# L1 attention: context read from its kept transpose, value bias added to the residual on GpSimd, batches written out

**Trace summary.** The page is one execution under the profiler, slowest core; times in us unless marked ns, Lnnn a source line. Parts: engine busy times, 40 slices in busy tenths (PEclk is TensorE's granted clock), DMA queues, the critical chain, the costliest instruction groups (busy, mean ns, idle before and its releaser), DMA issues. The chain is left out here.

```text
span 2930.9 us, 48991 instructions
## 1 busy us (share of the span) xinstructions
PE 2434.5 (83%) x18522; PEld 1697.5 (58%) x18594; DVE 1634.2 (56%) x4551; ACT 1257.8 (43%) x2498; POOL 567.7 (19%) x682
## 2 busy tenths in 40 slices
PE   5999999599898998988999996999988454888462
PEld 2777777477777777776665662455545222566341
DVE  4999999445445454447555653444443794444401
ACT  3767666345554455535332321333333452443130
POOL 2444444000000000002000004222121113210324
PEclk9999999799999999999999995999999555999576
DMA  2000000200000000010000000000000002000122
GB/s 80 4 3 3 2 3 1 96 1 0 0 0 0 0 0 0 0 48 13 1 1 0 0 1 11 2 1 2 2 2 2 1 0 65 2 2 2 42 63 68
DMA packets 36031, 38.23 MB, mean 13 GB/s; under 512 B 5488, under 2 KB 29872, under 8 KB 35248
## 3 DMA queue, kind: packets, MB, share of 16 engines
q1 hardware_dynamic: 28160, 23.34, 2.5%
q10 hardware_dynamic: 5680, 8.75, 0.9%
q0 software_dynamic: 2048, 4.20, 0.5%
HBM read 27.88 MB, written 8.39 MB: 12 GB/s over the span
## 5 line engine op out<-in xcount | busy, mean ns | idle before, releaser
L133 POOL TENSOR_TENSOR f_rstd<-f_var,minus_half 128x1 f32<-128x1 f32 (+1 forms) x136 | 79.2, 600 | 1042.8 <-DVE f_var L115 817.2
L1574 DVE TENSOR_REDUCE a_low<-a_s 128x4 f32<-128x820 f32 x128 | 129.4, 1011 | 250.5 <-PE a_s L1294 250.5
L755 DVE SCALAR_TENSOR_TENSOR f_hh<-f_ps,f_bu,f_hg 128x256 f32<-128x256 f32 x256 | 111.3, 479 | 166.6 <-ACT f_hg L639 166.6
L639 ACT ACTIVATE f_hg<-f_ps,f_bg 128x256 f32<-128x256 f32 x256 | 106.9, 471 | 206.8 <-PE f_ps L581 206.7
L1049 ACT ACTIVATE f_silu<-f_up 128x512 f32<-128x512 f32 x128 | 76.5, 597 | 237.0 <-PE f_up L997 236.8
L1125 DVE TENSOR_TENSOR f_hid<-f_silu,f_up 128x512 f32<-128x512 f32 x128 | 87.8, 687 | 116.6 <-ACT f_silu L1049 109.5
L590 PE MATMUL f_ps<-f_hh,f_wd 128*128 128x256 f32 x512 | 133.0, 382 | 16.4 <-DVE f_hh L755 16.4
L996 PE MATMUL f_up<-f_xt,f1w_w 128*128 128x512 f32 x256 | 135.3, 611 | 8.9 <-DVE f_hid L1125 8.7
L1006 PEld LDWEIGHTS f_y<-f1w_w,f_hid 128*128 128x128 f32 x1024 | 123.1, 192 | 26.8 <-issue 26.8
L581 PE MATMUL f_ps<-f_sl_all,f_wg 128*128 128x256 f32 x512 | 133.0, 382 | 5.8 <-ACT f_t_all L635 5.8
L997 PE MATMUL f_up<-f_xt,f1w_w 128*128 128x512 f32 x256 | 133.3, 603 | 0.0
(11 more groups left out here) (448 smaller groups left out, 6007.9 us busy)
## 6 DMA issues: line engine op xcount, KB each, us to landing
f1w_w<-in_L_ffn_W ACTq DMA_DIRECT2D x3, 1024.0 KB, 8.2
a_c<-in_ctx SPq DMA_DIRECT2D x64, 38.5 KB
f_wg<-in_L_ffn_Wg SPq DMA_DIRECT2D x1, 2048.0 KB, 9.3
f_wu<-in_L_ffn_Wu SPq DMA_DIRECT2D x1, 2048.0 KB, 13.7
f3w_w<-in_L_ffn_w ACTq DMA_DIRECT2D x1, 2048.0 KB, 8.3
f_rows_in<-f_zeros SPq DMA_DIRECT2D x4, 512.0 KB, 4.0
f_rows<-f_rows_in SPq DMA_DIRECT2D x8, 256.0 KB, 5.1
f_rows_out<-f_rows SPq DMA_DIRECT2D x8, 256.0 KB, 2.3
```

The source lines that it names most:

```text
L133: pool.tensor_tensor(out, in_, m.minus_half[0:in_.shape[0], 0:n], ALU.pow).then_inc(done, 1)
L639: ge = act.activation(hg[e % 2][:, c, :], gate_ps[e % 2][:, c, :], ACT.Gelu, bias=bg[:, e, c:c + 1])
L755: mul = dve.scalar_tensor_tensor(hh[k][:, c, :], up_ps[k][:, c, :], bu[:, e, c:c + 1], hg[k][:, c, :], ALU.add, ALU.mult)
L1574: dve.tensor_reduce(low_g, s_ps[:, :, 0:2 * SK].rearrange("p g (j n) -> p g j n", j=PAIR), AX.X, ALU.max, negate=True).then_inc(s.mx, 1)
```

**Starting point.**

| what | before |
|---|---|
| time, median of 3 (lowest to highest) | 2934.99 us (2932.24 to 2935.0) |
| the profiled execution: its time, its span | 2932.61 us, 2930.9 us |
| PE, DVE, ACT, POOL busy in the span | 83%, 56%, 43%, 19% |
| L1 attention: first DMA issue to last write of x | 1303.23 to 1389.58 us |
| P times V (L849) of batch 1 and of batch 27, start | 1317.93 and 1381.10 us |

**Reference program.**

```python
qp = jnp.einsum('bsd,de->bse', q, Wq) + bq      # q = layernorm(x)
kp = jnp.einsum('bsd,de->bse', k, Wk) + bk      # k = ctx
vp = jnp.einsum('bsd,de->bse', v, Wv) + bv      # v = ctx
logits = jnp.einsum('bqe,bke->bqk', qp, kp) * scale
attn = jax.nn.softmax(logits, axis=-1)
out = jnp.einsum('bqk,bke->bqe', attn, vp)
x = x + jnp.tanh(g_xattn[1]) * out
```

**Modification.** L1 attention no longer loads, transposes and copies the context: keys and values are projected from `m.ct`. The matmul that added the value bias to V is gone; GpSimd computes tanh(g) * bv once and adds it to each batch's x. The residual step on VectorE waits for that addition too. All four compute engines' programs use `unrolled`, which writes all 32 batches out in the order of `staggered`, with no loop and with constant addresses and wait values.

```diff
+def unrolled(eng, turns, lanes, places, steps):
+    lag = places // lanes
+    for i in range(places + min(steps), places * (turns + 1) + lag * (lanes - 1)):
+        turn, i = i // places - 1, i % places
+        for l in sorted(range(lanes), key=lambda l: (i - lag * l) % places):
+            place = (i - lag * l) % places
+            own_turn = turn if i >= lag * l else turn - 1
+            if place in steps and 0 <= own_turn < turns:
+                steps[place](own_turn, l)
+            if place - places in steps and 0 <= own_turn + 1 < turns:
+                steps[place - places](own_turn + 1, l)
...
-        @block.sync
-        def _(sp):
-            load_context(sp, io, s, lane, c_in, TURNS)
...
                 pe.wait_ge(s.xn, nth(t, l))
-                pe.wait_ge(c_in[l], 16 * t + 16)
-                pe.transpose(ps[l][:, 0, 0:S], lane[l].xn[:], m.ident[:])
-                pe.transpose(ps[l][:, 0, S:S + SC], lane[l].c[:], m.ident[0:SC, 0:SC]).then_inc(s.xt_ps, 1)
+                pe.transpose(ps[l][:, 0, 0:S], lane[l].xn[:], m.ident[:]).then_inc(s.xt_ps, 1)
...
-                pe.matmul(ps[l][:, 1, S:S + SC], m.wk1[:], lane[l].ct[:], start=True, stop=True)
-                pe.matmul(ps[l][0:SC, 1, 256:256 + D], lane[l].ct[:], m.wv1[:], start=True, stop=False)
-                pe.matmul(ps[l][0:SC, 1, 256:256 + D], m.ones_row[:, 0:SC], m.rows[:, m.row_bv1, :],
-                          start=False, stop=True).then_inc(s.qkv_ps, 1)
+                ct = m.ct[:, SC * (t * LANES + l):SC * (t * LANES + l) + SC]
+                pe.matmul(ps[l][:, 1, S:S + SC], m.wk1[:], ct, start=True, stop=True)
+                pe.matmul(ps[l][0:SC, 1, 256:256 + D], ct, m.wv1[:], start=True, stop=True).then_inc(s.qkv_ps, 1)
...
-                act.copy(lane[l].xt[:], ps[l][:, 0, 0:S])
-                act.copy(lane[l].ct[:], ps[l][:, 0, S:S + SC]).then_inc(s.xt, 1)
+                act.copy(lane[l].xt[:], ps[l][:, 0, 0:S]).then_inc(s.xt, 1)
...
-            staggered(pool, TURNS, LANES, PLACES, {-3: root_ln})
+            def add_bias(t, l):
+                xb = m.x[:, D * (t * LANES + l):D * (t * LANES + l) + D]
+                pool.wait_ge(s.xn, nth(t, l))
+                pool.tensor_tensor(xb, xb, out_bias[:], ALU.add).then_inc(s.xb, 1)
+
+            pool.tensor_scalar(out_bias[:], m.rows[:, m.row_bv1, :], m.tg[:, 1:2], None, ALU.mult).then_inc(s.out_b, 1)
+            pool.wait_ge(s.out_b, 1)
+            unrolled(pool, TURNS, LANES, PLACES, {-3: root_ln, 1: add_bias})
...
                 dve.wait_ge(s.g, nth(t, l))
+                dve.wait_ge(s.xb, nth(t, l))
                 dve.wait_ge(s.o_ps, nth(t, l))
```

More of the change, by code:

```diff
@@ L798, in l1_attention @@
     s = semaphores(nc, ctx, "a1", "stats mv var_eps rstd xn xt_ps xt qkv_ps qkv s_ps s_max neg p pt_ps pt "
-                   "o_ps r g x c0 c1 c2 c3")
-    c_in = [s.c0, s.c1, s.c2, s.c3]
+                   "o_ps r g x out_b xb")
     def nth(turn, lane):
@@ L811, in l1_attention @@
             rstd=sb(f"rstd{l}", [S, 1]), xn=sb(f"xn{l}", [S, D]), xt=sb(f"xt{l}", [D, S]),
-            c=sb(f"c{l}", [SC, D]), ct=sb(f"ct{l}", [D, SC]), qt=sb(f"qt{l}", [D, S]), kt=sb(f"kt{l}", [D, SC]),
+            qt=sb(f"qt{l}", [D, S]), kt=sb(f"kt{l}", [D, SC]),
             v=sb(f"v{l}", [SC, D]), mx=sb(f"mx{l}", [S, 1]), neg=sb(f"neg{l}", [S, 1]), p=sb(f"p{l}", [S, SC]),
@@ L816, in l1_attention @@
         ps = [mem.enter_context(nc.psum_tensor(f"a1_ps{l}", [128, 2, 512], F32)) for l in range(LANES)]
+        out_bias = sb("out_bias", [128, D])
         block = mem.enter_context(nc.Block())
-        @block.sync
-        def _(sp):
-            load_context(sp, io, s, lane, c_in, TURNS)
         @block.tensor
@@ L849, in mix_v @@
                 pe.matmul(ps[l][:, 0, 0:D], lane[l].pt[:], lane[l].v[:], start=True, stop=True).then_inc(s.o_ps, 1)
-            staggered(pe, TURNS, LANES, PLACES, {0: inputs, 2: project, 5: scores, 8: transpose_p, 10: mix_v})
+            unrolled(pe, TURNS, LANES, PLACES, {0: inputs, 2: project, 5: scores, 8: transpose_p, 10: mix_v})
         @block.scalar
@@ L876, in copy_pt @@
                 act.copy(lane[l].pt[:], ps[l][0:SC, 1, 0:S]).then_inc(s.pt, 1)
-            staggered(act, TURNS, LANES, PLACES, {0: inputs, 2: copy_qkv, 6: exponential, 8: copy_pt})
+            unrolled(act, TURNS, LANES, PLACES, {0: inputs, 2: copy_qkv, 6: exponential, 8: copy_pt})
         @block.gpsimd
@@ L912, in residual @@
                 dve.wait_ge(s.g, nth(t, l))
+                dve.wait_ge(s.xb, nth(t, l))
                 dve.wait_ge(s.o_ps, nth(t, l))
                 dve.scalar_tensor_tensor(xb, ps[l][:, 0, 0:D], lane[l].g[:], xb, ALU.mult, ALU.add).then_inc(s.x, 1)
-            staggered(dve, TURNS, LANES, PLACES, {
+            unrolled(dve, TURNS, LANES, PLACES, {
                 -3: stats, -2: normalise, 5: maximum, 8: gate, 10: residual})
```

**Predicted.** It took L1 attention to be bound by TensorE and ScalarE waiting on each other, 2.38 us a batch; savings of 3.4 + 1.3 + 2 = 6.7 us, perhaps 1 us more, gave 2927.5 us, range 2919 to 2935 us.

**Outcome.** The edit hardly moved the run time (+0.37%).

| | before | changed |
|---|---|---|
| time, median (lowest to highest), 20 executions each | 2934.62 us (2929.7 to 2943.42) | 2946.73 us (2933.39 to 2951.43) |
| ratio | | 1.0037, 95% interval 1.0026 to 1.0049 |
| the profiled execution: its time, its span | 2932.61, 2930.9 us | 2951.2, 2949.4 us |

The change makes the kernel slower by 0.37%. Where it happened is plain in the stretch that the earlier trace rows show for before, and in the 50 us after it. The next fence has two windows of the changed kernel: length, then busy us (instructions) of TensorE, its weight loads, VectorE, ScalarE and GpSimd, then the granted clock of TensorE, the DMA share and GB/s.

What follows compares the result with a forecast made beforehand.

Steps and rivals of the forecast that it cites:

- no rival that was named: L1 attention: GpSimd's addition and VectorE's normalise slowing each other, or late program fetch; about 2942 us, slower chance 0.08.
- GpSimd's addition: L1 attention: adding the value bias on GpSimd fits into its idle time, its result needed three steps later; no cost.
- The step that failed: L1 attention, steady part: the context's transpose and copy lie in idle time, so removing them gives nothing there.
- The whole sum: Whole kernel: 3.4 us steady part, 1.3 us loop returns, 2 us block start; 6.7 us, perhaps 1 us more at the end.
- The start of the block: L1 attention's start, clock 0.58: two removed matmuls and the copy are waited for, 0.5 us for four batches, 2 us.
- a ring of waits: L1 attention, steady part: TensorE and ScalarE wait on each other, 2.38 us a batch, 2.16 us without the bias matmul.
- another ring: L1 attention: VectorE's normalise, small operations and GpSimd's root limit next at 2.25 us; 0.13 us times 26 batches, 3.4 us.
- a rival in which it and the normalise slow each other by 0.4 us: L1 attention: VectorE's path exceeds 2.38 us a batch, kernel about 2942 us; slower by over 0.2% had chance 0.08.
- The loop returns: L1 attention, batch 1 to 27: six returns of the loop cost 1.3 us, which go when the program is written out.

**Why the prediction was wrong.**

It forecast 2927.5 us and 60% for faster. The kernel became slower, and no rival that was named had the cause.

**The main cause.** The changed kernel runs L1 attention with TensorE's clock at half, because the change took away work that lay in a wait of TensorE. Soon after the stop of TensorE between the sublayers (3.3 us before, 3.4 us in the changed kernel), the granted clock falls to 0.50, in both kernels. Before, it was back at 1.00 some 11 us after TensorE's restart at 1305 us; in the profiled execution of the changed kernel it stayed at 0.50 for the rest of the block, and a batch took 2.97 us instead of 2.38. It isn't that execution alone: the mean granted clock of the whole program lies between 0.886 and 0.892 in the 20 executions of the changed kernel, and between 0.900 and 0.909 in 25 of the kernel before. L1 attention went from 87.4 to 101.2 us.

That this is the cause was shown by putting a single unread 77x77 transpose of constants, 0.23 us per batch, into the changed kernel, between TensorE's transpose of the normalised input and its product of P and V, where the context's transpose had stood: full clock, 2.34 us a batch, the block 83.2 us and the kernel 2925.26 us, ratio 0.9972. Against the changed kernel that is 18.0 us in the block; the medians, each against the kernel before, differ by 19.7 us (12.1 above, 7.6 below). In the four kernels with such unread work in every batch the mean granted clock was 0.899 to 0.908 in all 34 executions. The kernel before with only its attention written out kept its clock (1.00 in the steady part) and took 2925.55 us. With GpSimd's addition left out instead, the profiled execution still had 0.50 and 101.5 us.

The Trainium skill, page "TensorE: Matmul & The Clock Gate", section "What's actually happening", says that "the default state is throttled, and activity releases the throttle". The trace agrees that the half level is what remains when nothing releases it; it adds that TensorE was marked busy for 46.4 of 50 us at 0.50 and wasn't released.

**The step that failed.** "The context's transpose and copy lie in idle time of the steady part and give nothing there." The time of these instructions did lie in idle time, but taking the transpose away was not neutral: without it, and with the bias matmul back in the projection, the clock stayed at 0.50 and the kernel took 2952.94 us; an unread one in its place brought 1.00 back. The whole sum took the steady clock of 1.00 from the kernel before as given, though the change removed TensorE instructions, and the start of the block (a granted clock of 0.58 in 1308 to 1318 us) already showed that the clock moves here.

**The start of the block.** It was to save 2 us because the removed pieces are waited for at half clock, about 0.5 us a batch. The size held: from the block's first statistics to its first product of P and V it is 9.74 us in the changed kernel, 11.72 us before and 11.26 us in the kernel before with only its program written out. A batch at half clock took 2.97 us, and 3.39 us with the bias matmul put back. But the half clock then lasted for the whole block.

**The next limit.** Before, a batch is paced by a ring of waits in which TensorE's projection, ScalarE's copies and the product of P and V follow one another, 2.38 us. Without the bias matmul the prediction put it at 2.16 us, so that another ring would limit, VectorE's normalise and small operations and GpSimd's root, at 2.25 us. That held in kind in the four kernels with unread work, all at full clock: TensorE waited 0.47 us for VectorE's normalise, and that 0.36 us for the root. The size was 2.34 us, not 2.25: the gain is 0.04 us a batch instead of 0.13.

**GpSimd's addition.** It was said to fit into idle time, with a rival in which it and the normalise slow each other by 0.4 us. The addition starts 0.07 us ahead of the normalise, and the normalise takes 464 ns on average instead of 346 ns, ending 0.09 us after the addition. These 0.12 us are enough to cover the step from 2.25 to 2.34 us; no profile has the full clock with neither the addition nor the bias matmul, so it isn't shown apart. At half clock it doesn't lengthen the block (101.2 us with it, 101.5 us without). The Trainium skill, page "SBUF — State Buffer", section "Who interferes with whom", says that a VectorE tensor_scalar in a two-port mode and a GpSimd instruction exclude each other, and the one issued later is fully blocked. The trace agrees only in that the normalise gets longer: held back until the addition's end, it would have ended 0.35 us after it and not 0.09. Which mode it ran in, no run here shows.

**The loop returns.** They were put at 1.3 us. With only its program written out, the kernel before took 61.7 us from batch 1 to batch 27 instead of 63.2, and its L1 attention 85.6 us instead of 87.4, so that term held.

**What the sum left out.** The L1 feed-forward behind it went from 369.8 to 360.5 us, and to 360 or 361 us in all nine kernels with the written-out attention. This 9 us hides most of the 13.8 us by which L1 attention grew. A part that works the other way is not located: in each of these nine kernels the median, less that of before, is 2 to 8 us higher than the two L1 sublayers of its profile account for (7.6 us in the changed kernel, 5.4 us in the one with the unread transpose). So the kernel with the unread transpose came near the forecast of 2927.5 us by luck: its L1 attention saved 4.2 us instead of 6.7, the feed-forward sublayer 8.8 us more, and the part that isn't located took 5.4 us back.

**What to carry to other kernels.**

Idle time of TensorE is not free to widen. Before taking TensorE work off a stage of short dependent steps, look at the granted clock in that stage and at the stage's start: if it has just come back from half, count the stage at both levels, since the loss (here 0.6 us in each batch) can exceed the whole gain. If the clock stays at half, put an unread matmul or transpose into TensorE's wait rather than among the instructions that the next engine waits for, and time both forms. Compare the sublayers behind the change too: written-out code can shift the time of a loop that wasn't touched.

**What the runs showed of the hardware.**

With the unread transpose and matmul in the first 8 batches only, the clock fell at 1328 us in steady work whose marked waits were under 0.5 us, two batches after the last of them, and the kernel took 2937.8 us. A 77x128 matmul added to each batch of the changed kernel leaves the clock at 0.50 when it stands at the end of the projection, on which ScalarE waits, with GpSimd's addition left out (3.39 us a batch, 2952.94 us), and brings 1.00 back when it stands just behind the transpose of the normalised input (2.34 us a batch, 2925.39 us). How the chip decides isn't settled by these runs; they show only that work in TensorE's wait for the copy of P brought the clock back in each of the four kernels that had it in every batch.

The untouched L1 feed-forward had stops of VectorE in the kernel before, marked "issue":

```profile
1492.98 1.28 DVE L1125 TENSOR_TENSOR f_hid<-f_silu,f_up 128x512 f32<-128x512 f32 x2 [3.31 <-issue]
...
1585.20 1.28 DVE L1125 TENSOR_TENSOR f_hid<-f_silu,f_up 128x512 f32<-128x512 f32 x2 [3.11 <-issue]
```

They are gone in the changed kernel, and are 6.4 of the 9.3 us by which that sublayer got shorter. The DMA view of the stretch 1480 to 1600 us of before:

```profile
q14 instruction: 9, 0.07, 0.2%
```

and of 1490 to 1610 us of the changed kernel:

```profile
q8 instruction: 1, 0.02, 0.0%
q14 instruction: 1, 0.01, 0.0%
```

Nine packets of instructions were loaded in that stretch of the feed-forward loop before, two after. That the code's position in memory decides this is a guess; it wasn't tested by itself.
